# Four levels of a triangular inverse on 32x32 blocks instead of 64x64 blocks

## The chip, the cores and the metric

The kernel runs on one core of a Trainium2 chip. The metric is device time in microseconds (us); smaller is better. A kernel is timed in several runs, of which the median counts; one further execution is recorded by the hardware profiler.

## What is computed

Three layers on x of shape (8, 256, 128): a feed-forward of switched attention heads, a delta-rule attention, and the same feed-forward again. The change touches the delta rule, which works on chunks of 64 rows for 4 heads:

```python
def step(S, xs):
    qc, kc, vc, bc = xs
    kb = kc * bc[:, None]
    A = jnp.tril(kb @ kc.T, -1)
    U = solve_triangular(eye + A, vc * bc[:, None] - kb @ S, lower=True)
    o = qc @ S + jnp.tril(qc @ kc.T) @ U
    return (S + kc.T @ U, o)
```

For each of 8 sequences there are 4 chunks and 4 heads, so 16 unit lower triangular matrices of 64x64 to invert. All arithmetic is fp32.

## The kernel before

A sequence is handled in one turn of the delta phase, in two tiles t of 128 partitions; a tile holds two chunks, one in partitions 0 to 63 and one in 64 to 127. The five engines run five instruction streams, joined by semaphores. Their common order is a list written out by hand, `DELTA_ORDER`: it goes through the 28 groups of the inverse (list `INVERSE`) and puts between them the steps of the scan of the sequence before (S, ws, out, square, gate, turn, residual), of the front of the next one (norms, beta, keys, gates, tq, gram, X0) and of the input of the one after (stats, normalize, xT, conv, silu, proj). The first turn has groups of the feed-forward between its own, and no scan; the last turn has the front of the next feed-forward.

The inverse doubles: X0 is the inverse of the 2x2 blocks on the diagonal, and each level k joins two blocks of size 2^k into one of twice the size. AA holds eye + A, XX the present X and its transpose, for all 8 pairs of tile and head. A level takes, per tile, the group T (AA with X, written to PSUM by TensorE, L1414), its mask on VectorE into TT (L859, multiplied with the mask of the level, `own_mlev`), and the groups U and V (TensorE again, with TT), which give the new transpose and the new X, copied to XX by ScalarE (L1121). Levels 1 to 4 have T, U and V, level 5 has T and V. In every group a matmul is a 64x64 block times 64 columns, for 4 heads and the two chunks, at two positions on the diagonal of the array. Up to and with level 4 all that is not zero in X lies in 32x32 blocks on the diagonal.

TensorE waits in T for the copies of U and V of the level before, in U and V for the mask of T. X0 is made on VectorE (L812 to L814: add the identity, mask, transpose in 32x32 blocks); ahead of the groups stands a semaphore increment `tiles_begun`. The scan on TensorE and VectorE goes S1 (L1425), mask (L826), ws1 (L1431), subtraction (L831), S2, and so on to ws3 and out (L1437, L1441). Behind `out` come the squares and the keys on VectorE, then the normalisation L732 of the input whose transposes are L1462; `tq` is L1476, `turn` L1448, gram L1485 with its mask L802, the input projection L1467. After the inverse: WT (L1385) and Uv (L1395). In the setup GpSimd makes the masks (`masks()`), then expands the first value mix (L682), which feeds L1300, small 32x32 matmuls of the feed-forward on four diagonal positions.

Of the kernel before, what the change touches and what calls it, by code (L numbers as in the profile page):

```python
# [19 lines left out]
ALU = mybir.AluOpType  # L20
# [4 lines left out]
P = 128  # L25
# [177 lines left out]
def build(nc, hid, conv_w, dWq, dWk, dWv, dWb, dWg, norm_w, dWo, fWq, fWk, fWv, fWs, fWd, fWo, out):  # L203
    with ExitStack() as ctx:
        def sb(name, shape, dt=F32):
            return ctx.enter_context(nc.sbuf_tensor(name, shape, dt))
# [68 lines left out]
        dWo_sb = sb("dWo_sb", [P, C])  # L275
        pr = sb("pr", [P, NT, 2 * HD * DK + 2 * HD * DV + HD])
        TT = sb("TT", [P, NT, HD, CH])

# [293 lines left out]
        def _(pool):  # L574
# [37 lines left out]
            def masks():  # L612

                pool.wait_ge(ident_ready, 1)

                def keep(ap, base, pattern, channel):

                    step.link(pool.affine_select(out=ap, in_=ap, compare_op=ALU.is_ge, fill=0.0, base=base, pattern=pattern,
                                                 channel_multiplier=channel))


                step.link(pool.memset(m3[:, :, :], 1.0))
                step.link(pool.memset(m3[0:CH, :, CH:P], 0.0))
                keep(m3[:, 0, :], -1, [[1, P]], -1)
                keep(m3[:, 1, :], 0, [[1, P]], -1)
                for r in (chunk(0), chunk(1)):
                    step.link(pool.tensor_copy(own_m3[r, :, :], m3[r, :, r]))
                    step.link(pool.tensor_copy(own_ident[r, :], ident[r, r]))

                step.link(pool.memset(mhead, 1.0))  # L630
                keep(mhead, 0, [[-DP, HD], [0, DV]], 1)
                keep(mhead, DP - 1, [[DP, HD], [0, DV]], -1)


                for k in range(1, LEVELS):
                    s, mask_k = 1 << k, mlev[:, k - 1, :]
                    halves = mask_k.rearrange("p (n two s) -> p n two s", two=2, s=s)
                    step.link(pool.memset(mask_k, 1.0))
                    step.link(pool.memset(halves[:, :, 1, :], 0.0))
                    keep(halves[:, :, 0, :], -s, [[-2 * s, P // (2 * s)], [0, s]], 1)  # L640
                    keep(halves[:, :, 0, :], 2 * s - 1, [[2 * s, P // (2 * s)], [0, s]], -1)
                step.link(pool.memset(m0, 0.0))
                odd = m0.rearrange("p (n two) -> p n two", two=2)[:, :, 1]
                step.link(pool.affine_select(out=odd, in_=odd, compare_op=ALU.not_equal, fill=1.0, base=0,
                                             pattern=[[-2, P // 2]], channel_multiplier=1))
                for r in (chunk(0), chunk(1)):
                    step.link(pool.tensor_tensor(own_m0[r, :], ident[r, r], m0[r, r], ALU.subtract))
                    step.link(pool.tensor_tensor(own_mlev[r, :, :], ident[r, r].unsqueeze(1).to_broadcast([CH, LEVELS - 1, CH]), mlev[r, :, r],
                                                 ALU.subtract))
                pool.sem_inc(masks_done, 1)  # L650

            def delta_turn(jobs, i, tag, inverse, scan, front, s, part=None, pre=None):
# [46 lines left out]
        def _(dve):  # L699
# [35 lines left out]
            def delta_turn(jobs, i, tag, inverse, scan, front, s, part=None, pre=None):  # L735
# [31 lines left out]
                def front_step(what):  # L767
                    AA, qkp, vb, gn = AA_of[1 - s], qkp_of[1 - s], vb_of[1 - s], gn_of[1 - s]
                    beta = sg[:, :, v_w:v_w + HD]
                    if what == "norms":  # L770

                        if front == 0:
                            moved(dve, jobs, "proj0", i)
                            moved(dve, jobs, "proj1", i)
                        else:
                            for b in (2, 3) if front == 1 else (6, 7):
                                dve.wait_ge(free[b], jobs.begin(b, i) + CREDIT[b])
                        step.link(dve.tensor_tensor(sqs[:, :, :], pr[:, :, 0:qk_w], pr[:, :, 0:qk_w], ALU.mult))
                        step.link(dve.tensor_reduce(ss[:, :, :], sqs[:, :, :].rearrange("p n (g d) -> p n g d", d=DK), X, ALU.add))
                        dve.tensor_scalar(ss[:, :, :], ss[:, :, :], 1e-24, None, ALU.max).then_inc(ss_ready, 1)  # L780
                    elif what == "beta":
                        dve.wait_ge(gexp_ready, front + 1)
                        step.link(dve.tensor_scalar(beta, beta, 0.5, 0.5, ALU.mult, ALU.add))
                    elif what == "keys":

                        dve.wait_ge(rn_ready, front + 1)
                        for w, at, g in ((2, 0, 0), (0, HD * DK, HD)):
                            step.link(dve.tensor_tensor(qkp[:, :, w, :, 0:DK], by_head(pr[:, :, at:at + HD * DK], DK),
                                                        heads_over(rn[:, :, g:g + HD], DK), ALU.mult))
                        dve.tensor_tensor(qkp[:, :, 1, :, 0:DK], qkp[:, :, 0, :, 0:DK], heads_over(beta, DK), ALU.mult).then_inc(qkp_ready, 1)  # L790
                    elif what == "gates":

                        dve.tensor_tensor(by_head(vb[:, :, :], DV), by_head(pr[:, :, qk_w:qk_w + v_w], DV), heads_over(beta, DV), ALU.mult)
                        step.link(dve.scalar_tensor_tensor(gn[:, :, :], sg[:, :, 0:v_w], 1.0, pr[:, :, qk_w + v_w:qk_w + 2 * v_w],
                                                           ALU.add, ALU.mult))
                        step.link(dve.tensor_tensor(by_head(gn[:, :, :], DV), by_head(gn[:, :, :], DV),
                                                    normw[:, :].unsqueeze(1).unsqueeze(1).to_broadcast([P, NT, HD, DV]), ALU.mult))
                    elif what.startswith("gram"):

                        b, g = jobs.bank(what + tag), HD * int(what[4]) + int(what[5])  # L800
                        filled(dve, jobs, what + tag, i)
                        dve.tensor_tensor(AA[:, g, :, :], bank[b][:, 0:2 * CH].rearrange("p (w t) -> p w t", w=2),  # L802
                                          own_m3[:, :, :], ALU.mult).then_inc(free[b], 1)

                    elif what.startswith("X0"):


                        t = int(what[3])
                        at, X0 = AA[:, HD * t:HD * t + HD, 0, :], XX_of[1 - s][:, HD * t:HD * t + HD, :, :]
                        for h in range(HD):  # L810
                            moved(dve, jobs, f"gram{t}{h}{tag}", i)
                        step.link(dve.tensor_tensor(at, at, own_ident.unsqueeze(1).to_broadcast([P, HD, CH]), ALU.add))  # L812
                        step.link(dve.tensor_tensor(X0[:, :, 1, :], at, own_m0.unsqueeze(1).to_broadcast([P, HD, CH]), ALU.mult))
                        dve.transpose(X0[:, :, 0, :], X0[:, :, 1, :]).then_inc(X0_ready, 1)  # L814

                def scan_step(what):
                    gn = gn_of[1 - s]
# [33 lines left out]
                for stage, what in DELTA_ORDER:  # L851
                    if part is not None and what not in part:
                        continue
                    if stage == "inverse" and inverse is not None and what[0] == "T":
# [1 line left out]
                        k, t = what[1:]  # L856
                        job = f"T{k}{t}{tag}"
                        filled(dve, jobs, job, i)
                        dve.tensor_tensor(TT[:, t, :, :], bank[jobs.bank(job)][:, 0:HD * CH].rearrange("p (h t) -> p h t", h=HD),  # L859
                                          own_mlev[:, k - 1, :].unsqueeze(1).to_broadcast([P, HD, CH]),  # L860
                                          ALU.mult).then_inc(free[jobs.bank(job)], 1)
                    elif stage == "scan" and scan is not None:
                        scan_step(what)
                    elif stage == "front" and front is not None:
# [134 lines left out]
        def _(act):  # L999
# [104 lines left out]
            def delta_turn(jobs, i, tag, inverse, scan, front, s, part=None, pre=None):  # L1104
# [9 lines left out]
                for stage, what in DELTA_ORDER:  # L1114
                    if part is not None and what not in part:
                        continue
                    if stage == "inverse" and inverse is not None:
                        if what[0] in ("U", "V") and what != "Uv":

                            (w, k, t), job = what, f"{what[0]}{what[1]}{what[2]}"  # L1120
                            act.activation(XX[:, HD * t:HD * t + HD, 0 if w == "U" else 1, :],  # L1121
                                           out_of(job)[:, 0:HD * CH].rearrange("p (h t) -> p h t", h=HD), ACT.Copy).then_inc(freeing(job), 1)
                        elif what == "WT":
                            for c in range(2):
                                act.activation(WT_by_chunk[:, :, c, :], out_of(f"WT{c}")[:, 0:NT * CH].rearrange("p (n t) -> p n t", n=NT),
# [35 lines left out]
        def _(pe):  # L1161
# [203 lines left out]
            def delta_turn(jobs, i, tag, inverse, scan, front, s, part=None, pre=None):  # L1365
# [10 lines left out]
                def inverse_step(what):  # L1376
# [21 lines left out]
                    else:  # L1398
# [9 lines left out]
                        o = out_of(f"{w}{k}{t}")  # L1408
                        pe.sem_inc(tiles_begun, 1)
                        for h in range(HD):  # L1410
                            for r in (chunk(0), chunk(1)):
                                a, xx, n = AA[r, HD * t + h, 0, :], XX[r, HD * t + h, :, :], TT[r, t, h, :]
                                left, right = {"T": (a, xx[:, 0, :]), "U": (xx[:, 1, :], n), "V": (n, xx[:, 1, :])}[w]
                                last = pe.matmul(o[r, CH * h:CH * h + CH], left, right, start=True, stop=True)  # L1414
                        done(last, f"{w}{k}{t}")

# [110 lines left out]
```

## Time and profile before

| | us |
|---|---|
| median of 3 runs | 1038.53 (1033.77 to 1042.74) |
| the profiled execution | 1041.02 |
| its span on the core | 1039.3 |
| TensorE matmul busy | 944.3 (91%) |
| TensorE weight load busy | 743.1 (72%) |
| VectorE busy | 720.6 (69%) |
| ScalarE busy | 521.1 (50%) |
| GpSimd busy | 214.9 (21%) |
| mean granted TensorE clock | 0.954 |

The chain of work that ended last belongs to TensorE for 77% of the span and to VectorE for 11%; the inverse's groups (L1414) are 9% of it. In the profile PE is TensorE's matmuls, PEld its weight loads, DVE VectorE, ACT ScalarE, POOL GpSimd. An fp32 matmul of the program stands in the trace as two weight loads and two matmuls. The ends of matmuls are modelled, and their time includes the way through the array, so a matmul's own length says little of the pace: that is read from the starts of a series. The delta phase lies between 398 and 652 us.

### The profile page before, as it was taken

The page shows a single profiled execution, that of the slowest core. Times are in us where ns is not written, and L with a number is a line of the kernel's source. Part 1 is how long each engine was busy: PE and PEld are TensorE (multiplying, and loading weights), DVE is VectorE, ACT ScalarE, POOL GpSimd, SP SyncE. Part 2 cuts the span into 40 slices and gives each one's busy share as a digit, 9 for nine tenths or more (in the row PEclk, how much of TensorE's full clock was granted, in tenths as well). Part 3 has the DMA queues.
Part 4 walks back from the last instruction along what each step waited for, and adds up shares of the span by engine and source line. Part 5 has one row for each costly group of instructions (what it writes and reads, how often), then busy time and mean ns, then how long its engine had stood idle before and what let it go on. Part 6 is the DMA issues. An engine that isn't in the chain of part 4 may idle for free.

```text
span 1039.3 us, 37950 instructions
## 1 busy us (share of the span) xinstructions
PE 944.3 (91%) x16714; PEld 743.1 (72%) x16714; DVE 720.6 (69%) x1441; ACT 521.1 (50%) x1104; POOL 214.9 (21%) x245
## 2 busy tenths in 40 slices
PE   4699999999999887999999988799999999999984
PEld 2577878777777655777777767567778787787763
DVE  4878888878887744566656546468878888788711
ACT  2255665656656443343334333145756656666551
POOL 7302121321213213112222100011221213212122
PEclk9799999999999898999999989589999999999996
DMA  5010101101011000000000001001101011010101
GB/s 125 14 20 10 22 13 21 25 8 22 14 20 24 7 2 7 3 3 3 3 3 3 3 3 22 1 3 23 25 10 22 10 21 27 8 22 14 20 3 46
DMA packets 46274, 17.00 MB, mean 16 GB/s; under 512 B 36769, under 2 KB 46113, under 8 KB 46113
## 3 DMA queue, kind: packets, MB, share of 16 engines
q1 hardware_dynamic: 45296, 14.19, 7.1%
q8 instruction: 134, 2.20, 0.9%
q10 hardware_dynamic: 816, 0.39, 0.2%
q14 instruction: 28, 0.22, 0.1%
HBM read 3.04 MB, written 1.05 MB: 4 GB/s over the span
## 4 chain that ended last, share of the span: by engine, by line
PE 77%; DVE 11%; issue 5%; ACT 4%; POOL 2%; DMA 1%; SPq 0%; POOLq 0%; DVEq 0%; ACTq 0%
PE bank L1259 11%; PE bank L1414 9%; PE bank L1241 9%; PE bank L1300 7%; PE bank L1264 5%; PE bank L1230 4%; PE bank L1221 4%; PE bank L1319 3%; PE bank L1327 3%; PE bank L1214 3%; PE bank L1223 2%; PE bank L1222 2%; PE bank L1243 2%; DVE negm L918 2%; PE bank L1209 2%
## 5 line engine op out<-in xcount | busy, mean ns | idle before, releaser
L918 DVE TENSOR_REDUCE negm<-bank 128x2 f32<-128x512 f32 x256 | 164.2, 683 | 35.3 <-PE bank L1230 31.8
L1032 ACT ACTIVATE PT<-bank 128x512 f32<-128x512 f32 x256 | 137.7, 611 | 57.5 <-PE bank L1243 57.0
L689 POOL TENSOR_TENSOR bdo<-maskP,own 128x512 f32<-128x512 f32 x64 | 89.9, 1437 | 297.3 <-DMA maskP<-maskT 297.3
L1259 PE MATMUL bank<-PT,v 128*32 128x256 f32 x2048 | 133.2, 402 | 5.1 <-ACT PT L1032 4.5
L912 DVE TENSOR_TENSOR qkl<-bank,qkh 128x512 fp32r<-128x512 f32 x128 | 86.2, 683 | 58.0 <-ACT qkh L1045 57.9
L1045 ACT ACTIVATE qkh<-bank 128x512 fp32r<-128x512 f32 x128 | 75.5, 602 | 87.2 <-PE bank L1223 85.2
L1259 PEld LDWEIGHTS bank<-PT,v 128*32 128x32 f32 x2048 | 91.1, 168 | 37.0 <-issue 19.9
L1038 ACT ACTIVATE attn<-bank 128x256 f32<-128x256 f32 x128 | 70.5, 658 | 84.8 <-PE bank L1259 84.8
L682 POOL TENSOR_TENSOR bdv<-mixT,own_pair 128x256 f32<-128x256 f32 x64 | 46.9, 767 | 236.8 <-DVE mixT L907 236.8
L1221 PE MATMUL bank<-xTh,Wh 128*128 128x256 f32 x256 | 90.1, 352 | 2.2 <-DVE qkl L912 1.9
L1300 PE MATMUL bank<-pvT,bdv 32*32 32x64 f32 x4096 | 74.0, 221 | 3.6 <-issue 3.3
L1241 PE MATMUL bank<-qkh 64*128 64x256 f32 x512 | 63.0, 320 | 13.0 <-ACT PT L1032 9.9
L1223 PE MATMUL bank<-xTh,Wl 128*128 128x256 f32 x256 | 74.4, 291 | 0.0
L1222 PE MATMUL bank<-xTl,Wh 128*128 128x256 f32 x256 | 74.3, 290 | 0.0
L1300 PEld LDWEIGHTS bank<-pvT,bdv 32*32 32x32 f32 x4096 | 63.6, 108 | 13.7 <-issue 7.5
L1230 PE MATMUL bank<-qkh 64*128 64x256 f32 x512 | 63.2, 318 | 9.8 <-DVE negm L918 9.7
L1069 ACT ACTIVATE vm<-bank 128x512 f32<-128x512 f32 x64 | 38.3, 598 | 59.3 <-PE bank L1300 59.3
L1264 PE MATMUL bank<-PT,ones 128*32 128x256 f32 x1024 | 67.5, 379 | 0.0
L1230 PEld LDWEIGHTS bank<-qkh 64*128 64x128 f32 x512 | 47.4, 193 | 27.2 <-issue 22.6
L1099 ACT ACTIVATE yT<-bank 64x256 f32<-64x256 f32 x128 | 51.5, 403 | 29.5 <-PE bank L1319 28.4
L1241 PEld LDWEIGHTS bank<-qkh 64*128 64x128 f32 x512 | 41.9, 185 | 31.6 <-issue 14.5
L1221 PEld LDWEIGHTS bank<-xTh,Wh 128*128 128x128 f32 x256 | 50.3, 196 | 18.6 <-issue 4.9
(213 smaller groups left out, 1875.4 us busy)
## 6 DMA issues: line engine op xcount, KB each, us to landing
pvT<-pv SPq DMA_DIRECT2D x256, 32.0 KB
maskP<-maskT SPq DMA_DIRECT2D x64, 32.0 KB, 1.9
x<-L_attn_hidden_states SPq DMA_DIRECT2D x1, 896.0 KB, 8.8
out<-x SPq DMA_DIRECT2D x1, 896.0 KB, 4.8
bdv<-L_ffn_Wq SPq DMA_DIRECT2D x1, 512.0 KB, 4.7
bdv<-L_ffn_Wk SPq DMA_DIRECT2D x1, 512.0 KB, 6.6
bdv<-L_ffn_Wv ACTq DMA_DIRECT2D x1, 256.0 KB, 5.3
bdv<-L_ffn_Wo SPq DMA_DIRECT2D x1, 256.0 KB, 7.2
```

The source lines that it names most:

```text
L689: pool.tensor_tensor(bdo[:, j:j + 8, :, :], maskP[:, :, j:j + 8].rearrange("p e l -> p l e").unsqueeze(2).to_broadcast([P, 8, 8, E]), own4 ...
L918: dve.tensor_reduce(negm[:, :, DH * (h % 2) + h // 2], bank[b][:, :].rearrange("p (n j) -> p n j", n=NT), X, ALU.max, negate=True).then_in ...
L1032: act.activation(PT[:, slot + a, :, :], read(f"ST{c}{a}")[:, :].rearrange("p (t i) -> p t i", t=NT), ACT.Exp, scale=DH ** -0.5).then_inc(f ...
L1221: pe.matmul(oa, Wh[:, h, :], xTh[:, :], start=True, stop=False)
L1222: pe.matmul(oa, Wh[:, h, :], xTl[:, :], start=False, stop=False)
L1223: last = pe.matmul(oa, Wl[:, h, :], xTh[:, :], start=False, stop=True)
L1230: last = [pe.matmul(o[a][:, L * t:L * t + L], qkh[heads(a), c, 0, P * t:P * t + P], qkh[heads(a), c, 1, :], start=True, stop=True) for a i ...
L1241: pe.matmul(o[a][:, L * t:L * t + L], keys[heads(a), c, 1, P * t:P * t + P], queries[heads(a), c, 0, :], start=keys is qkh and queries is ...
L1259: last = pe.matmul(o[32 * j:32 * j + 32, L * half:L * half + L], v[:, 32 * half:32 * half + 32, H * tj + h], PT[:, h % 8, tj, :], start=(t ...
L1264: last = pe.matmul(sums[32 * j:32 * j + 32, 0:L], ones[:, g, :], PT[:, (GH * g + j) % 8, tj, :], start=(g == 0 and tj == 0), stop=(g == NG ...
L1300: last = pe.matmul(o[r, DH * k:DH * k + DH], mix_rows[r, 8 * j + k, :, :].rearrange("p m h -> p (m h)"), pvT[r, 8 * j + k, :], start=True, ...
L1414: last = pe.matmul(o[r, CH * h:CH * h + CH], left, right, start=True, stop=True)
```

## The change

Levels 1 to 4 work on the 32x32 blocks alone: a group is, for 4 heads and four quarters of the partitions, a 32x32 block times 32 columns, each quarter on its own diagonal position. X, its transpose and T are stored with 32 columns in place of 64 for these levels (TC lies over TT). The T mask and the copies then handle 128x128 elements in place of 128x256. At the end of level 4 the copies spread each block to its side of 64 columns, by two copies with a factor of 0 or 1 per partition (`own_side`). X0 gets one more addition that folds the two sides together, and its transpose is half as wide. The setup makes the two new masks on GpSimd, by five fills and four copies. Level 5 is as before.

```diff
+        TC = TT[:, 0, :, :].rearrange("p h (t c) -> p t h c", t=NT)
+        own_lev = sb("own_lev", [P, LEVELS - 2, 32])
+        own_side = sb("own_side", [P, 2])
...
+                step.link(pool.memset(own_side[:, :], 0.0))
+                for q in range(NQ):
+                    step.link(pool.tensor_copy(own_lev[quarter(q), :, :], own_mlev[quarter(q), 0:LEVELS - 2, quarter(q % 2)]))
+                    step.link(pool.memset(own_side[quarter(q), q % 2:q % 2 + 1], 1.0))
...
-                        dve.transpose(X0[:, :, 0, :], X0[:, :, 1, :]).then_inc(X0_ready, 1)
+                        step.link(dve.tensor_tensor(X0[:, :, 1, 0:32], X0[:, :, 1, 0:32], X0[:, :, 1, 32:CH], ALU.add))
+                        dve.transpose(X0[:, :, 0, 0:32], X0[:, :, 1, 0:32]).then_inc(X0_ready, 1)
...
+                        if k < LEVELS - 1:
+                            dve.tensor_tensor(TC[:, t, :, :], o[:, 0:HD * 32].rearrange("p (h t) -> p h t", h=HD),
+                                              own_lev[:, k - 1, :].unsqueeze(1).to_broadcast([P, HD, 32]), ALU.mult).then_inc(free[jobs.bank(job)], 1)
...
+                            elif k < LEVELS - 2:
+                                act.activation(to[:, :, 0:32], o[:, 0:HD * 32].rearrange("p (h t) -> p h t", h=HD), ACT.Copy).then_inc(freeing(job), 1)
+                            else:
+                                for side in range(2):
+                                    last = act.activation(to[:, :, 32 * side:32 * side + 32], o[:, 0:HD * 32].rearrange("p (h t) -> p h t", h=HD),
+                                                          ACT.Copy, scale=own_side[:, side:side + 1])
+                                last.then_inc(freeing(job), 1)
...
                         for h in range(HD):
+                            if k < LEVELS - 1:
+                                for q in range(NQ):
+                                    r = quarter(q)
+                                    a, xx, n = AA[r, HD * t + h, 0, quarter(q % 2)], XX[r, HD * t + h, :, 0:32], TC[r, t, h, :]
+                                    left, right = {"T": (a, xx[:, 0, :]), "U": (xx[:, 1, :], n), "V": (n, xx[:, 1, :])}[w]
+                                    last = pe.matmul(o[r, 32 * h:32 * h + 32], left, right, start=True, stop=True)
+                                continue
```

## Rows read from the trace of the kernel before

**Rows 1.** Windows of one turn: length, busy us (instructions) of PE, PEld, DVE, ACT, POOL, clock, DMA.
```profile
494.50:502.00 7.50, 7.48 (x158) 6.05 (x154) 4.37 (x15) 2.23 (x6) 2.62 (x1) 1.00 0.01 2
502.00:507.50 5.50, 4.80 (x122) 4.06 (x120) 4.00 (x19) 2.09 (x6) 2.75 (x3) 1.00 0.01 4
507.50:513.80 6.30, 6.17 (x118) 4.90 (x120) 4.37 (x13) 3.15 (x8) 0.01 (x1) 1.00 0.01 3
513.80:517.00 3.20, 2.71 (x74) 2.21 (x69) 3.08 (x9) 1.38 (x4) 0.00 (x0) 1.00 0.00 0
```

**Rows 2.** Timeline, weight loads of three groups: start, length, instructions, [idle before <-releaser].
```profile
496.88 0.55 PEld L1414 LDWEIGHTS bank<-aT,TT 64*64 64x64 f32 x16 [0.17 <-issue]
...
497.49 0.29 PEld L1425 LDWEIGHTS bank<-bdo,odd_h 64*128 64x128 f32 x2
...
503.93 0.55 PEld L1414 LDWEIGHTS bank<-aT,TT 64*64 64x64 f32 x16
...
504.40 0.55 PEld L1414 LDWEIGHTS bank<-TT,aT 64*64 64x64 f32 x16
```

**Rows 3.** Timeline, bursts of matmuls of six shapes (weights' rows*columns, moving rows x columns).
```profile
254.06 1.10 PE L1300 MATMUL bank<-pvT,bdv 32*32 32x64 f32 x64
...
492.15 0.46 PE L1385 MATMUL bank<-odd_l,odd_h 64*32 64x64 f32 x32 [0.53 <-issue]
...
493.39 1.12 PE L1395 MATMUL bank<-odd_l 64*64 64x32 f32 x32
...
494.34 1.13 PE L1414 MATMUL bank<-aT,bdv 64*64 64x64 f32 x32
...
507.52 0.44 PE L1462 MATMUL bank<-ident,xn 128*128 128x128 f32 x2 [0.44 <-DVE xn L732]
...
508.68 0.87 PE L1476 MATMUL bank<-ident,odd_h 128*128 128x128 f32 x6
```

**Rows 4.** Groups by line: count, busy us, mean ns of one matmul, idle before.
```profile
L1300 PE MATMUL bank<-pvT,bdv 32*32 32x64 f32 x4096 | 74.0, 221 | 3.6 <-issue 3.3 <-ACT vm L1069 0.3
```

**Rows 5.** Timeline, scan steps S1, mask, ws1, subtraction, and the start of out.
```profile
495.40 0.48 PE L1425 MATMUL bank<-bdo,odd_h 64*128 64x128 f32 x2
...
496.01 0.28 DVE L826 TENSOR_TENSOR PT<-bank,self_f 128x128 f32<-128x128 f32 x1
...
496.52 0.43 PE L1431 MATMUL bank<-PT,bdo 128*64 128x128 f32 x2
...
496.99 0.29 DVE L831 TENSOR_TENSOR bdo<-bdo,bank 64x128 f32<-64x128 f32 x1 [0.70 <-PE bank L1431]
...
502.15 0.44 PE L1437 MATMUL bank<-PT,odd_l 128*64 128x128 f32 x4
```

**Rows 6.** Timeline, the end of X0_0, the gram masks, the gram matmuls behind them.
```profile
516.31 0.45 DVE L814 STREAM_TRANSPOSE odd_l<-odd_l 128x256 f32<-128x256 f32 x1
...
516.68 0.45 DVE L802 TENSOR_TENSOR odd_h<-bank,self_f 128x128 f32<-128x128 f32 x2
...
516.99 0.63 PE L1485 MATMUL bank<-odd_l 32*64 32x128 f32 x8 [0.33 <-DVE odd_h L802]
```

**Rows 7.** Timeline: two narrow copies in a row; the last mask and V51.
```profile
492.71 0.45 ACT L1125 ACTIVATE bdo<-bank 128x128 f32<-128x128 f32 x2 [0.66 <-PE bank L1385]
...
520.36 0.39 DVE L859 TENSOR_TENSOR TT<-bank,self_f 128x256 f32<-128x256 f32 x1
...
520.89 0.30 PE L1414 MATMUL bank<-aT,TT 64*64 64x64 f32 x3
```

**Rows 8.** Windows of 1 us in the last turn, columns as in rows 1.
```profile
641.00:642.00 1.00, 0.00 (x0) 0.00 (x0) 0.97 (x4) 0.00 (x0) 0.00 (x0) 1.00 0.34 48
...
644.00:645.00 1.00, 1.00 (x25) 1.00 (x24) 0.58 (x1) 0.59 (x2) 0.00 (x0) 0.50 0.08 12
```

**Rows 9.** Timeline of GpSimd in the setup: the first value mix.
```profile
34.53 2.89 POOL L682 TENSOR_TENSOR bdv<-mixT,own_pair 128x256 f32<-128x256 f32 x4 [1.82 <-DVE mixT L907]
```

**Rows 10.** Chain of waits in the last turn: start, length, piece.
```profile
617.71 1.05 PE bank L1414 x16
```

More of the change, by code:

```diff
@@ L858, in delta_turn @@
                         filled(dve, jobs, job, i)
-                        dve.tensor_tensor(TT[:, t, :, :], bank[jobs.bank(job)][:, 0:HD * CH].rearrange("p (h t) -> p h t", h=HD),
-                                          own_mlev[:, k - 1, :].unsqueeze(1).to_broadcast([P, HD, CH]),
-                                          ALU.mult).then_inc(free[jobs.bank(job)], 1)
+                        o = bank[jobs.bank(job)]
+                        if k < LEVELS - 1:
+                            dve.tensor_tensor(TC[:, t, :, :], o[:, 0:HD * 32].rearrange("p (h t) -> p h t", h=HD),
+                                              own_lev[:, k - 1, :].unsqueeze(1).to_broadcast([P, HD, 32]), ALU.mult).then_inc(free[jobs.bank(job)], 1)
+                        else:
+                            dve.tensor_tensor(TT[:, t, :, :], o[:, 0:HD * CH].rearrange("p (h t) -> p h t", h=HD),
+                                              own_mlev[:, k - 1, :].unsqueeze(1).to_broadcast([P, HD, CH]),
+                                              ALU.mult).then_inc(free[jobs.bank(job)], 1)
                     elif stage == "scan" and scan is not None:
@@ L1120, in delta_turn @@
                             (w, k, t), job = what, f"{what[0]}{what[1]}{what[2]}"
-                            act.activation(XX[:, HD * t:HD * t + HD, 0 if w == "U" else 1, :],
-                                           out_of(job)[:, 0:HD * CH].rearrange("p (h t) -> p h t", h=HD), ACT.Copy).then_inc(freeing(job), 1)
+                            to, o = XX[:, HD * t:HD * t + HD, 0 if w == "U" else 1, :], out_of(job)
+                            if k == LEVELS - 1:
+                                act.activation(to, o[:, 0:HD * CH].rearrange("p (h t) -> p h t", h=HD), ACT.Copy).then_inc(freeing(job), 1)
+                            elif k < LEVELS - 2:
+                                act.activation(to[:, :, 0:32], o[:, 0:HD * 32].rearrange("p (h t) -> p h t", h=HD), ACT.Copy).then_inc(freeing(job), 1)
+                            else:
+                                for side in range(2):
+                                    last = act.activation(to[:, :, 32 * side:32 * side + 32], o[:, 0:HD * 32].rearrange("p (h t) -> p h t", h=HD),
+                                                          ACT.Copy, scale=own_side[:, side:side + 1])
+                                last.then_inc(freeing(job), 1)
                         elif what == "WT":
@@ L1410, in inverse_step @@
                         for h in range(HD):
+                            if k < LEVELS - 1:
[5 more added lines that the diff above has]
+                                continue
                             for r in (chunk(0), chunk(1)):
                                 a, xx, n = AA[r, HD * t + h, 0, :], XX[r, HD * t + h, :, :], TT[r, t, h, :]
-                                left, right = {"T": (a, xx[:, 0, :]), "U": (xx[:, 1, :], n), "V": (n, xx[:, 1, :])}[w]
+                                left, right = {"T": (a, xx[:, 0, :]), "V": (n, xx[:, 1, :])}[w]
                                 last = pe.matmul(o[r, CH * h:CH * h + CH], left, right, start=True, stop=True)
```

## The prediction

> **What bounds the kernel now.** I read the table of stages first, then the timeline of one delta turn. The delta phase runs from 398 to 652 us of the span. Its middle turns are nearly equal, 30.0 us each; I walk the one around 494 to 521 us. The stages show TensorE (PE) busy for 7.48 of 7.50 us, then 4.80 of 5.50, 6.17 of 6.30 and 2.71 of 3.20, always at full clock [rows 1]. So PE sets the pace in the first and third stage, and in the two others something else does: there PE waits for VectorE (DVE). The first matmul at 507.52 waits for the normalisation [rows 3], and the one at 516.99 for the gram masks behind X0 [rows 6].
>
> A turn has 28 groups of the inverse (one T, U or V of one level and one tile); 24 belong to the first four levels. A group is 8 matmuls of the program, 16 in the trace, as every fp32 matmul is two passes there. Two groups back to back start 0.47 us apart; where a matmul of another tile shape follows, it starts 0.61 us on [rows 2], so a change of shape costs about 0.14 us.
>
> **The change part by part.** *PE groups.* Before, a group is 4 heads x 2 passes = 8 rounds on two positions. After, it is 8 rounds again, on four positions, with half the weight columns and half the moving columns. All depends on how long a round is. From a burst's length less one matmul's 0.22 us [rows 4], over one matmul fewer than its count [rows 3]: 64 weight and 64 moving columns, (1.13-0.22)/31 x 2 = 59 ns; 64 weight and 32 moving (L1395), 58 ns; 32 weight and 64 moving (L1300), (1.10-0.22)/63 x 4 = 56 ns. 128 by 128 (L1476 against L1462), (0.87-0.44)/4 = 108 ns. So a round follows the larger of the two counts, some 0.85 ns a column, with weights loaded behind the running matmul. No row has both at 32. The low end for it is 31 ns, four times the 7.9 ns at which L1385 sends its matmuls ((0.46-0.22)/31); the high end is 56 ns, should a round be fixed below 64 columns. I take 32 ns, since halving 108 gave 56 to 59. A group then takes 0.26 instead of 0.47 us, and its result is there 0.45 instead of 0.68 us after its start.
>
> The Trainium skill (TensorEngine Tiling (Array Packing), section Performance Considerations) speaks against this: every matmul has an overhead that makes a short free dimension as slow as a longer one, so no tiling factor should be taken from a small dimension. By that rule a round stays as it is and the time is that of rival 2; the rows with one side at 32 columns agree with it as well as with mine.
>
> *First stage.* It is also a chain of scan steps: S, its mask L826, ws, its subtraction L831, S. From S to ws I add 0.48 (matmul), 0.04, 0.28 (L826) and 0.14 for the hand-over from DVE to PE (520.89-520.75 [rows 7]), 0.94 us; from ws to the next S 0.43+0.04+0.29 and 0.21 (497.49 less the end of L831 [rows 2, 5]), 0.97 us. S1 itself waits for DVE now and stays; T10 behind Uv, a change of shape for 0.14, lies under that wait. Three such pairs are 5.73 us, and the norms on DVE, which stand between the second mask and the second subtraction, add an estimated 0.35. So `out` starts some 6.1 us after S1; now it is 502.15-495.40 = 6.75 [rows 5]. Nine groups at 0.21 less would be 1.9 us; only about 0.65 comes through.
>
> *Second stage.* From `out` to 507.52 the chain is DVE work that is not touched. The gain is 0. PE finishes its five groups sooner and stands still some 1.6 us instead of 0.4.
>
> *Third stage.* U30 to T41 are six groups. U30 needs no longer wait for its mask, which takes 0.28 (as L826 on 128x128 [rows 5]) in place of 0.39 (L859 [rows 7]): 0.1. U30, V30, U31 and V31 save 0.21 each, T40's result comes 0.23 sooner: 1.07. Against it stand 0.17 that the transposes at `turn` then wait for the gate on DVE (two masks shorter, else unchanged), and 0.1 that T40's mask waits for the gram masks ahead of it. Left: 0.9 us.
>
> *Fourth stage.* DVE's own chain: two masks save 0.13 each. X0 gets one more operation: about 0.29 and a 0.04 hand-over to itself, from the 128x128 sizes, while the half transpose saves about 0.15 of the 0.37 from L814 to L802 [rows 6]; +0.18. Together -0.08.
>
> *End of the turn.* V41's copy becomes two, 0.45 us as the pair L1125 has it [rows 7]; its result comes 0.23 sooner, so T51 behind it loses nothing. T50 now follows a group of another shape, +0.14, also behind that copy. X0_1 stands on DVE between the two masks of level 5, and V51 starts 0.14 behind the second [rows 7], so it has no cover: +0.18.
>
> A middle turn gains 0.65+0.9+0.08-0.18 = 1.45 us; six of them 8.7. In the first turn the early levels lie behind the output matmuls that wait for GpSimd and ScalarE; only the eight groups after them count, 1.2. In the last turn the groups stand among PE work, partly at half clock, where one takes 1.05 us and more [rows 10]; there I estimate 3 for its 24, half of what 24 x 0.21 and the doubled ones would give. Sum: -13.
>
> *Setup.* Nine small operations on GpSimd, chained: five fills at 0.2 and four copies at 0.35, 2.4 us, from rows of its setup. It idles 1.82 us before the first value mix [rows 9], and 0.6 us late there is about what its next wait absorbs: 0. At worst, with copies at 0.75, 1.9 us.
>
> *The clock.* This price falls due if the groups do get shorter. From 641 to 642 PE did nothing, at a granted clock still 1.00; from 644 to 645 it was busy throughout, at 0.50 [rows 8]. That is 1.2 GHz in place of 2.4. Other long pauses of the delta phase end the same way; the pauses of 0.4 us that the middle turns have now do not. The change makes two wide pauses in each middle turn: 1.6 us ahead of 507.5, and some 1.8 us in pieces among U40, U41 and gram12, where DVE is the pace. A spell at half speed costs about 1 us each in the third stage and at the turn's end (rounds doubled over some 3 us, less what falls into waits). If half of the 12 pauses bring one, +6. Both ends: 0 and +12.
>
> The sum is -13+6 = -7 against the profiled execution's 1041.0 (span 1039.3 and 1.7 around it), 1034. That execution is 2.5 above the median of the runs, so -7 from 1038.5 gives 1031.5; I forecast 1032.
>
> **The rivals.** *1, rounds as I say, and no spell at half clock:* 1038.5-13 = 1026, at best 1022 if the last turn gives more. For it: the new pauses are shorter than the one in rows 8. Against it: there are twelve, and the second kind comes in a stretch where PE would be busy for less than half of the time.
>
> *2, a round stays at 56 ns* (its length is fixed, or PE cannot send more): a group saves only 0.02, the masks T some 0.25 a turn, X0_1 and the shape changes (behind Uv, and at T50) give it back: -2, 1036. For it: with 64 weight columns, 32 moving ones were no quicker than 64 [rows 3].
>
> *3, slower: PE sends the doubled count of instructions too slowly.* A group has 32 matmuls and 32 weight loads now. Its place is every group, and it decides from 0.47/32 = 14.7 ns a matmul. At 20 ns a group takes 0.64, +0.17 x 24 x 0.6 (the share where PE is the pace) = 2.4 us a turn, eight turns +19: 1057. For it: L1385's 7.9 ns is one burst after a pause; in the long run L1300 shows 14 [rows 3]. Against: 14 is the length of its 64-column rounds.
> The Trainium skill (TensorE: Matmul & The Clock Gate, section Part 1: The HAM clock gate (the "warmup" mystery)) has a floor of about 25 ns from start to start however small a matmul is; if it held across positions, 32 of them would take 0.8 us and this rival would win. The rows of L1300 and L1385 show less, so it stays the least likely.
>
> **How the numbers follow.** Mine (short rounds, some spells at half clock) 0.42, with its own range 1027 to 1039; rival 1 0.20; rival 2 0.28; rival 3 0.10. Faster by over 1%, about what a measurement of this kernel can tell from no change, means under 1028: rival 1, and a quarter of mine: 0.31. Slower by over 1%: rival 3, 0.10. The rest, 0.59, is within 1%. The range leaves out rival 3 and a little below rival 1: 1022 to 1044 (rival 2 with the late setup and both shape changes in full).
>
> **What would show it.** In the profile after: a group of the first four levels with 32 matmuls, starting the next 0.26 us later where nothing waits (0.45: rival 2; over 0.5: rival 3). `out` some 0.6 us earlier after S1. PE still for about 1.6 us ahead of the normalised input's transposes. The granted clock of the middle turns under 1.00 (at 1.00: rival 1). V51 waiting for DVE. I would be wrong in another way if weight loads of four positions do not run side by side at 32 columns, or if the earlier finish of one engine puts DVE's masks in another order of waits than I walked.

## Result and the profile after

The changed kernel takes 1081.76 us (median; 1079.29 to 1083.22) against 1038.53: 1.039 times the time before, 95% interval 1.036 to 1.042. The forecast was 1032, at most 1044; the change is slower by 43 us.

The page of the changed kernel: its span, the line of engines (busy us, share, instructions), the clock in 40 slices, and the queue that brings instructions (packets, MB, share).

```profile
span 1079.5 us, 44151 instructions
...
PE 969.9 (90%) x19786; PEld 757.9 (70%) x19786; DVE 716.9 (66%) x1457; ACT 518.8 (48%) x1136; POOL 216.0 (20%) x254
...
PEclk9799999999999986675567657759999999999996
...
q8 instruction: 158, 2.59, 1.0%
```

Before, the span was 1039.3, PE had 16714 matmuls and q8 moved 134 packets, 2.20 MB. The mean granted clock fell from 0.954 to 0.878, and the clock's line shows where: in the middle slices, the delta phase. The weights WT of its last turn now start at 693.12 instead of 651.26, so 42 of the 43 us lie ahead of there. WT of one turn follows WT of the turn before 34.0 to 37.6 us later; it was 29.0 to 30.3. So the six middle turns lose 4.0 to 7.6 us each, 35 us in all. The first turn's WT starts 7.3 later (439.13 instead of 431.84), of which 1.7 are there already ahead of the delta phase; the last turn gains 0.7 (39.21 instead of 39.94).

Windows of about three turns, columns as in [rows 1] (length; busy us and instructions of PE, PEld, DVE, ACT, POOL; clock; DMA):

```profile
494.00:524.00 30.00, 27.59 (x774) 20.27 (x774) 13.64 (x51) 9.30 (x28) 3.06 (x2) 0.61 0.02 4
524.00:554.00 30.00, 27.45 (x825) 20.93 (x821) 14.29 (x46) 9.92 (x30) 2.32 (x2) 0.61 0.01 3
554.00:584.00 30.00, 27.51 (x851) 20.96 (x852) 16.80 (x60) 10.45 (x33) 5.38 (x3) 0.67 0.02 4
```

The windows of [rows 1] all stood at clock 1.00. PE is as busy as it was, DVE does less in the same time, and the clock is 0.61 to 0.67. The timeline at the head of one turn shows a second thing (start, length, instructions, [idle before <-releaser]):

```profile
512.52 0.64 PE L1439 MATMUL bank<-aT,bdv 32*32 32x32 f32 x50
514.23 0.32 PE L1439 MATMUL bank<-aT,bdv 32*32 32x32 f32 x14 [1.07 <-issue]
514.48 0.48 PE L1455 MATMUL bank<-bdo,odd_h 64*128 64x128 f32 x2
514.90 0.45 PE L1439 MATMUL bank<-TT,aT 32*32 32x32 f32 x32
515.35 0.43 PE L1461 MATMUL bank<-PT,bdo 128*64 128x128 f32 x2
515.71 0.65 PE L1439 MATMUL bank<-aT,TT 32*32 32x32 f32 x32
```

L1439 is the new 32x32 group. At 514.90 a group runs as forecast: 32 matmuls in 0.45 us, (0.45-0.2)/31 = 8 ns each, and the next shape starts 0.45 behind (0.61 in [rows 2]). But the pair of groups at 512.52 breaks off after 50 of its 64 matmuls, and PE stands for 1.07 us with no semaphore to wait for ("issue"). At 515.71 a group is 0.65 long: half clock. The waits of PE between 400 and 700 us (us in total, times, longest):

```profile
PE bank L1439 <- issue: 18.0, 22, 1.8
PE bank L1407 <- issue: 4.2, 8, 0.5
```

Of these only the second line, the weights WT, stood in the kernel before (L1385 there, 0.53 at 492.15 [rows 3]). In the first turn two stops of the feed-forward (L1341) take 3.5 us together; before, one took 0.9. And windows of 3 us from the same turn, columns as above:

```profile
512.00:515.00 3.00, 1.93 (x99) 1.62 (x99) 0.80 (x3) 0.46 (x2) 0.00 (x0) 1.00 0.00 0
515.00:518.00 3.00, 3.00 (x102) 2.25 (x101) 1.43 (x5) 1.13 (x4) 0.00 (x0) 0.62 0.03 5
518.00:521.00 3.00, 3.00 (x101) 2.35 (x100) 1.40 (x7) 0.29 (x2) 2.51 (x1) 0.50 0.02 5
530.00:533.00 3.00, 3.00 (x73) 2.25 (x72) 2.40 (x7) 1.65 (x4) 0.00 (x0) 0.50 0.03 5
```

The clock falls right behind the stop, and 15 us later, in a window that PE works through without a gap, it is still at 0.50. The other falls look alike: the trace's record of the clock has eleven between 430 and 660 us, and each begins during a stop of L1439 or at most 2.3 us behind one; the spells at 0.50 last 3.4 to 30.7 us. So there were two suspects: what holds the clock down, and what stops PE inside a group.

### The profile page after: what moved, and what is told of

Same layout as the page of the kernel before. It is cut to its first block, busy times and chain, and to the rows that moved or that the text cites. A ratio compares the mean times of both kernels' runs of the same rounds, so it can differ in the third digit from the quotient of the medians.

```text
span 1079.5 us, 44151 instructions
## 1 busy us (share of the span) xinstructions
PE 969.9 (90%) x19786; PEld 757.9 (70%) x19786; DVE 716.9 (66%) x1457; ACT 518.8 (48%) x1136; POOL 216.0 (20%) x254
## 3 DMA queue, kind: packets, MB, share of 16 engines
q8 instruction: 158, 2.59, 1.0%
## 4 chain that ended last, share of the span: by engine, by line
PE 77%; DVE 9%; issue 6%; ACT 4%; POOL 2%; DMA 0%; SPq 0%; POOLq 0%; DVEq 0%; ACTq 0%
PE bank L1281 11%; PE bank L1263 8%; PE bank L1439 7%; PE bank L1322 6%; PE bank L1286 4%; PE bank L1252 4%; PE bank L1243 4%; PE bank L1341 3%; PE bank L1349 3%; PE bank L1236 3%; PE bank L1245 2%; PE bank L1244 2%; PE bank L1444 2%; PE bank L1265 2%; DVE negm L931 2%
## 5 line engine op out<-in xcount | busy, mean ns | idle before, releaser
L1281 PE MATMUL bank<-PT,v 128*32 128x256 f32 x2048 | 130.7, 396 | 5.3 <-ACT PT L1045 4.7
```

What stands on the lines that cost most here:

```text
L1281: last = pe.matmul(o[32 * j:32 * j + 32, L * half:L * half + L], v[:, 32 * half:32 * half + 32, H * tj + h], PT[:, h % 8, tj, :], start=(t ...
```

## The experiments

Three theories. **P**: pauses of PE lower the clock, as the prediction had it. **C**: the clock follows the columns that stream, and short groups have too few. **I**: PE gets its instructions too late, as a group has 32 matmuls and 32 loads instead of 16 and 16. The kernel before, timed beside these runs, took 1038.67 to 1040.14 us. The quoted expectations use the letters as here. The edits are given in short form.

**Twice the columns** (e1_wide): each 32x32 matmul streams its 32 columns twice.

```
-  pe.matmul(o[r, 32*h : 32*h+32], left, right)
+  pe.matmul(o[r, 64*h : 64*h+64] as (2, 32), left, right broadcast to (32, 2, 32))
```

> The changed kernel, in which every matmul of the 32x32 groups streams its 32 columns twice (64 moving columns, the second copy unused): same number of instructions, round 56 instead of 32 ns. Theory P (the clock falls because PE stands still too often and too long): the longer groups fill the pauses, granted clock of the middle turns 0.95 or more, time 1030 to 1045. Theory C (the clock follows the columns that stream, not the time that PE is at work): the same here, 1030 to 1045. Theory I (the doubled count of instructions stops PE about once or twice a turn for 1 us, whatever the clock): stops stay as many as in the changed kernel, some 20, time 1050 to 1060 even at full clock.

Measured: 1077.49 us, ratio 1.039 [1.032, 1.045]. A window, the timeline of one interrupted and one whole group, and the waits of L1439:

```profile
524.00:554.00 30.00, 25.35 (x880) 19.56 (x874) 15.79 (x52) 10.28 (x33) 2.28 (x2) 0.94 0.02 3
```

```profile
499.84 0.30 PE L1439 MATMUL bank<-TT,odd_l 32*32 32x64 f32 x5 [0.22 <-issue]
501.83 1.06 PE L1439 MATMUL bank<-TT,odd_l 32*32 32x64 f32 x27 [1.69 <-issue]
...
514.51 0.65 PE L1439 MATMUL bank<-TT,aT 32*32 32x64 f32 x32
```

```profile
PE bank L1439 <- issue: 22.2, 32, 1.7
```

The clock is nearly back, the time is not. So stops with little of the low clock cost about as much as the whole change, which speaks for I. The clock's eight falls between 430 and 630 us again come at most 2.4 us behind a stop, but no spell lasts longer than 6.8 us.

**Filling the pauses** (e2_fill): matmuls of no use where the prediction saw pauses.

```
   if what == "xT":
+      2 matmuls of 384 columns, then the wait for xn_ready
   ...
+  one matmul of 512 columns ahead of gram12
```

> The changed kernel with matmuls of no use in the two pauses of a turn: two of 384 columns ahead of the wait for the normalised input, one of 512 columns ahead of gram12; the groups are as in the changed kernel. P: the clock comes back, over 0.85 in the middle turns, time 1045 to 1065 (the stops of PE remain). C: the groups hold the clock down as before, 0.60 to 0.70, time 1082 to 1095.

Measured: 1091.05, ratio 1.050 [1.044, 1.056]; clock 0.897 over the run, 0.72 to 0.89 in the windows from 494 to 584 us, 20.0 us of stops in L1439. The clock rises a little and the filling costs more than that brings. Two things move at once here, so it weighs little; the 1045 to 1065 us that P expected did not come.

**Half the columns in the kernel before** (e3_half_columns): 64x64 weights, 16 matmuls a group, but 32 of 64 columns.

```
-  pe.matmul(o[r, 64*h : 64*h+64], left, right)
+  m = 64 if level 5 else 32
+  pe.matmul(o[r, 64*h : 64*h+m], left, right[:, 0:m])    # masks and copies read those 32 twice
```

> The kernel before, in which the groups of levels 1 to 4 stream 32 of the 64 moving columns (the copies and masks read these 32 twice, so half of each block is left out of the computation and its numbers mean nothing). Rounds stay at 58 ns by the 64 weight columns, and the number of instructions and the pauses stay as before. P: clock 1.00 in the middle turns, time within 1% of before. C: clock of the middle turns down to 0.6 to 0.8, time 1060 or more.

Measured: 1116.86, ratio 1.076 [1.071, 1.081], with the instruction count of before (37950). Windows:

```profile
494.00:524.00 30.00, 29.42 (x452) 23.55 (x450) 12.80 (x40) 9.29 (x25) 1.16 (x1) 0.61 0.01 2
524.00:554.00 30.00, 30.00 (x424) 25.45 (x422) 15.40 (x51) 7.52 (x20) 4.22 (x3) 0.50 0.01 2
474.50:480.50 6.00, 5.95 (x148) 4.73 (x149) 1.72 (x7) 2.37 (x7) 0.00 (x0) 1.00 0.01 3
```

PE is busy for all of 30.00 us and the clock is 0.50 throughout. At half clock PE has more to do, so that alone could be an effect of the low clock. The last window shows what comes ahead of a fall: at full clock PE is busy for 5.95 of 6.00 us, and from 480.68 the clock is down for 34 us. No pause does this; the columns do. C is shown as a cause by itself, in a kernel with neither stops in its groups nor more instructions.

**Half the levels** (e4_two_levels): the change for levels 1 and 2 only (`k <= 2` in place of `k < LEVELS - 1`, on all engines).

> The change for levels 1 and 2 alone (spread to 64 columns at the end of level 2; levels 3 to 5 as before). P: pauses come only behind 12 of the 24 groups, the pause ahead of gram12 and most of the one ahead of the normalised input go; clock 0.9 or more, time 1035 to 1048. C: half of the loss, about 1060. I: half of the stops, some 10 us, about 1045 to 1050.

Measured: 1075.76, ratio 1.036 [1.031, 1.041]; the clock of the windows from 494 to 584 us is 0.73 to 0.84. Half of the groups brings nearly all of the loss, so it doesn't grow evenly with their number. The stops have not halved either: 5.8 us in the narrow groups and 6.8 in Uv (L1418), the group of short matmuls behind WT.

**More instructions without more columns** (e5_more_instructions): the kernel before with 16 semaphore increments more a group, four ahead of each of 4 heads. The expectation says 32; the trace counts 3072 (L1413), which is 24 groups x 8 turns x 16, half of the change's extra instructions.

```
   for h in range(HD):
+      if k < LEVELS - 1:
+          for _ in range(4): pe.sem_inc(tiles_begun, 1)
```

> The kernel before, whole, with 32 semaphore increments more on PE in each group of levels 1 to 4 (four behind each head's start); columns, weights, masks and copies as before, so nothing pauses or streams less. If PE stops because its instructions don't come fast enough (I): 1050 to 1075 us at a clock of about 0.95, with 15 to 30 us of PE idle that is ascribed to issue between 400 and 700 us (the kernel before has about 7) and about 158 instruction packets instead of 134. If the loss of the change comes from the clock alone (C, P): 1035 to 1045 us, issue idle about 7. If the increments themselves hold PE up, the groups of 0.47 us get longer evenly and no stops of a microsecond show.

Measured: 1395.45, ratio 1.343 [1.340, 1.347]. It tells nothing of the supply: the increments hold PE up themselves. The time comes to (1395-1040)/3072 = 116 ns each, some of which may be the lower clock (0.778 over the run). A group lasts over 2 us, which the timeline shows:

```profile
507.04 2.20 PE L1417 MATMUL bank<-aT,TT 64*64 64x64 f32 x16
509.60 2.29 PE L1417 MATMUL bank<-TT,aT 64*64 64x64 f32 x16 [0.37 <-issue]
```

**The other engines' part alone** (e6_other_engines): PE's groups as 16 matmuls of 64x64 weights and 64 columns again; masks, copies and X0 as changed. The setup is too, except that four fills with 0.01 stand in place of its four copies; what this computes is not the inverse.

> The change with its PE groups turned back into 16 matmuls of 64x64 weights and 64 columns (the 32 columns read twice), so what is left of the change is the work of the other engines: narrow masks and copies, the addition in X0, the two copies of level 4. The masks hold 0.01 instead of blocks, and what it computes is not the inverse. By I (PE's instruction supply is what costs, apart from the clock) the count is as before, the stops go, and the other engines' part shows alone: 1030 to 1040 us, clock about 0.95. If the other engines' part carries some of the loss (X0 later, copies doubled): 1045 to 1055 us with no stops.

Measured: 1039.66, ratio 1.001 [0.999, 1.003], clock 0.954. What the change does on DVE, ACT and GpSimd is worth nothing either way. The loss is PE's alone.

**Half the matmuls, all the columns** (e7_half_the_matmuls): the wide form of e1_wide, one matmul for two heads.

```
-  for h in range(4):  matmul of (2, 32) columns per position
+  for h in (0, 2):    matmul of (4, 32) columns per position
```

> The wide form of the change (64 columns a head) with half of its 32x32 matmuls: one matmul of 128 columns a position serves two heads, so a group of levels 1 to 4 has 16 matmuls as in the kernel before, on the same four positions and with the same columns in all as the wide form. The odd heads' own blocks are left out. By I the stops go (issue idle 7 to 10 us between 400 and 700 us) and with them 25 to 40 us of the wide form's 1077: 1035 to 1052 us. By P (pauses behind short groups) it stays at 1065 to 1080 us, with stops or without.

Measured: 1041.47, ratio 1.002 [0.999, 1.005]. Window, group and waits:

```profile
524.00:554.00 30.00, 27.99 (x628) 19.47 (x620) 18.54 (x67) 11.24 (x35) 5.38 (x3) 1.00 0.01 3
```

```profile
500.32 0.64 PE L1440 MATMUL bank<-TT,aT 32*32 32x128 f32 x16
```

```profile
PE bank L1440 <- issue: 0.7, 3, 0.2
```

This is the cleanest pair of the study. Positions, size of the weights, columns in all, masks and copies are those of e1_wide, and a whole group has the same length, 0.64 against 0.65 us. Only the number of matmuls is halved, and with it that of the weight loads. Stops in the groups go from 22.2 to 0.7 us, the clock to 1.00, and the time falls by 1077.5-1041.5 = 36 us. That the number of instructions costs this is shown; the stops are 21.5 of the 36 us, and how the rest divides is not. That PE waits for their supply is read from the trace below, under e11.

**Half the matmuls, the change's columns** (e8_half_the_matmuls_narrow): as the last, with (2, 32) columns for two heads, so 256 columns a position as in the change.

> The change with half of its matmuls and all of its columns: one 32x32 matmul of 64 columns writes the places of two heads, so a group of levels 1 to 4 has 16 matmuls (as the kernel before) and each of the four positions streams 256 columns a group (as the change; the kernel before and the last run with half the matmuls stream 512). Odd heads' own blocks are left out. By C (the clock follows the columns that a position streams) the stops go, but the middle turns still show a clock of 0.6 to 0.8, and the time is 1055 to 1085 us. If the low clock of the change came from its stops or its pauses, it is back near 0.95 here, and the groups of 0.3 us bring 1020 to 1035 us.

Measured: 1050.87, ratio 1.009 [1.005, 1.013]. Windows, and three lines of the timeline (S1, `out`, the transposes of the normalised input):

```profile
494.00:524.00 30.00, 25.70 (x615) 18.28 (x614) 17.97 (x65) 11.18 (x35) 5.38 (x3) 0.90 0.01 3
554.00:584.00 30.00, 28.29 (x501) 19.77 (x498) 13.79 (x50) 8.94 (x28) 5.38 (x3) 0.61 0.01 2
```

```profile
498.82 0.48 PE L1457 MATMUL bank<-bdo,odd_h 64*128 64x128 f32 x2 [0.21 <-DVEq L829]
...
504.66 0.44 PE L1469 MATMUL bank<-PT,odd_l 128*64 128x128 f32 x4 [0.28 <-DVEq L841]
...
510.19 0.44 PE L1494 MATMUL bank<-ident,xn 128*128 128x128 f32 x2 [1.26 <-DVE xn L739]
```

```profile
508.00:511.00 3.00, 1.70 (x56) 1.09 (x51) 2.83 (x11) 0.62 (x2) 1.78 (x1) 1.00 0.02 5
511.00:514.00 3.00, 3.00 (x41) 2.17 (x40) 1.92 (x6) 1.81 (x6) 0.00 (x0) 0.50 0.00 0
```

Stops in the groups are 1.2 us, and still the clock falls, to 0.61 in one turn. Here C and P are not told apart. Three of the falls (449.55, 510.99, 541.71) come 0.8 to 1.1 us behind a wait of 1.26 us for the normalised input, the very pause that the prediction named; in e7 this wait is 0.62 us and no fall follows. The longest spell, 27 us from 565.61, has no such pause ahead of it, which speaks for C. Together they cost 9 us against the run before, not 40. The four runs together, in us:

| | as many matmuls as before | twice as many |
|---|---|---|
| 512 columns a position and group | 1041.5 (e7) | 1077.5 (e1) |
| 256 columns | 1050.9 (e8) | 1081.8 (the change) |

Twice the matmuls cost 36 or 31 us; half the columns cost 9 or 4, of which the 4 is not clear of the noise (both runs of that column stand at a ratio of 1.039). The number of matmuls is the larger cause.

**One level** (e9_one_level): `k <= 1`.

> The change at level 1 alone; levels 2 to 4 as before, nothing left out. A quarter of the extra matmuls and of the missing columns. If the loss grows with the dose: 1045 to 1052 us (a quarter of 43 us and a little more, as two levels already cost 37 us), clock about 0.94, issue idle 10 to 15 us between 400 and 700 us. If there is a point from which the loss sets in at once: 1036 to 1042 us below it, or 1065 to 1080 us above it.

Measured: 1064.25, ratio 1.023 [1.020, 1.025]: more than the 1045 to 1052 of an even dose, and less than all. Two windows and one group:

```profile
434.00:464.00 30.00, 27.13 (x709) 21.33 (x705) 18.47 (x65) 12.03 (x35) 5.39 (x3) 1.00 0.01 3
464.00:494.00 30.00, 27.89 (x587) 22.25 (x588) 13.87 (x50) 10.27 (x29) 5.38 (x3) 0.72 0.01 3
```

```profile
504.20 0.37 PE L1440 MATMUL bank<-aT,bdv 32*32 32x32 f32 x18
505.46 0.62 PE L1440 MATMUL bank<-aT,bdv 32*32 32x32 f32 x46 [0.89 <-issue]
```

Stops in level 1's groups are only 4.0 us here, with 2.8 more in Uv and the wide groups, so most of these 24 us are turns at low clock: 30.8 and 31.2 us from WT to WT in two turns at 1.00, 35.2 to 36.2 in three others. In two of the three the clock goes down right behind a stop: at 506.98 behind the one above, at 469.44 behind one of 1.20 us that ended at 468.99. The third fall (575.25) has no stop over 0.3 us in the 6 us ahead of it. Why a quarter of the change is enough to keep the clock down for 14 to 17 us, neither C nor I says; it stays open.

**Only the last turn** (e10_last_turn): all four levels changed, in the eighth turn alone.

> The change in the last of the eight turns of the inverse alone, nothing left out; there PE stands idle for masks (2.08 us at 642.17 and 0.76 at 650.06 in the trace of before), so it can spend less on columns and instructions, and 384 extra matmuls are an eighth of the change's. If every turn of the change loses alike: an eighth of 43 us, so 1042 to 1048 us. If the loss needs a PE that is busy all the time, the turn ends about 2 us sooner by its shorter chain of groups and masks: 1034 to 1039 us, better than both kernels by a little.

Measured: 1040.87, ratio 1.001 [0.998, 1.004]. WT of that turn starts 38.86 us behind the WT before it (611.96 to 650.82) against 39.94 in the kernel before, with 2.7 us of stops in it. Its waits, and two groups back to back at full clock:

```profile
PE bank L1447 <- issue: 2.7, 4, 1.3
```

```profile
628.94 0.45 PE L1447 MATMUL bank<-aT,TT 32*32 32x32 f32 x32
629.21 0.48 PE L1447 MATMUL bank<-TT,aT 32*32 32x32 f32 x32
```

Even where PE has time to spare, the groups bring only 1.1 us, which don't show at the end. No version here beats the kernel before.

**Where the stops lie** (e11_shifted): the change with 20 more instructions of PE in the setup.

```
   def setup_first():
+      for _ in range(20): pe.sem_inc(tiles_begun, 1)
```

> The change, whole, with 20 semaphore increments ahead of PE's first instruction in the setup, so that every later instruction of PE lies 20 places further on in its program. In the change PE stops in the first pair of groups of each turn after 53, 51, 50, 48, 47 and 45 of the 64 matmuls. If the stops lie at fixed places of the program (each 256 instructions, a 16 KB packet), a load and a matmul being two instructions, they come about 10 matmuls sooner: after some 43, 41, 40, 38, 37 and 35. If instead PE outruns its supply after a burst of some 50 short matmuls, wherever the burst lies, they stay at 45 to 53. The time stays within 10 us of 1082 in both cases.

Measured, one execution: 1071.92. The first stop of three turns in the change, then of the same turns here:

```profile
475.39 0.64 PE L1439 MATMUL bank<-odd_l,odd_h 32*32 32x32 f32 x51
477.37 0.32 PE L1439 MATMUL bank<-odd_l,odd_h 32*32 32x32 f32 x13 [1.35 <-issue]
...
550.15 0.62 PE L1439 MATMUL bank<-odd_l,odd_h 32*32 32x32 f32 x48
551.86 0.33 PE L1439 MATMUL bank<-odd_l,odd_h 32*32 32x32 f32 x16 [1.09 <-issue]
```

```profile
473.43 0.57 PE L1441 MATMUL bank<-odd_l,odd_h 32*32 32x32 f32 x42
474.86 0.38 PE L1441 MATMUL bank<-odd_l,odd_h 32*32 32x32 f32 x22 [0.86 <-issue]
...
507.83 0.55 PE L1441 MATMUL bank<-aT,bdv 32*32 32x32 f32 x40
509.27 0.39 PE L1441 MATMUL bank<-aT,bdv 32*32 32x32 f32 x24 [0.88 <-issue]
...
542.06 0.54 PE L1441 MATMUL bank<-odd_l,odd_h 32*32 32x32 f32 x39
543.47 0.40 PE L1441 MATMUL bank<-odd_l,odd_h 32*32 32x32 f32 x25 [0.87 <-issue]
```

After 51, 50 (at 512.52, shown above) and 48 matmuls in the change, after 42, 40 and 39 here: 9 or 10 sooner, which are the 20 instructions. So the stops lie at fixed places of PE's program and not behind a burst of a certain length. Whether the 10 us are an effect of the shift, a single execution does not settle.

Counting in the traces tells which places, and what PE waits for there. PE's records (loads, matmuls, semaphore instructions) number 34468 in the kernel before and 40612 in the change, which is 134 and 158 packets of 256, and 164 more in both. Numbered in order of their starts, the groups' 19 stops over 0.3 us in the change end at place 193 or 194 of a block of 256 in 15 cases, and the other four at most 16 places ahead of there; all 21 in e1 and all 16 here end at 193 or 194. Each of these that ends at 193 or 194 does so 2.15 to 2.93 us behind the start of the last packet on q8, the queue of instructions. For the stop that ends at 514.23 that packet started at 511.87 (82 GB/s in the last column):

```profile
511.80:512.00 0.20, 0.20 (x14) 0.20 (x12) 0.00 (x0) 0.20 (x1) 0.00 (x0) 1.00 0.27 82
```

In none of the thirteen traces do two packets of q8 start less than 3.26 us apart. Between 430 and 650 us a block of 256 takes PE at least 5.1 us in the kernel before and 5.0 in e7, but 3.5 in e1 and 2.8 in the change, stops included. So I holds in its own terms, as far as a trace can tell: PE stands because the next 256 instructions are not there yet.

## Why the prediction was wrong

**What held.** *The round.* A new matmul follows the last after 8 ns, so a round on four positions takes 32 ns as taken, and the group is shorter: with the clock up two groups start 0.27 us apart (628.94 and 629.21 in e10); 0.26 was forecast and 0.47 was before [rows 2]. So rival 2 fell, and here the measurement decides against the rule behind it (the Trainium skill, TensorEngine Tiling (Array Packing), section Performance Considerations). The floor of about 25 ns from start to start (the Trainium skill, TensorE: Matmul & The Clock Gate, section Part 1: The HAM clock gate (the "warmup" mystery)) does not hold across positions, where 8 ns were measured.
*First and second stage.* In e8, at full clock, `out` starts 504.66-498.82 = 5.84 us behind S1; forecast 6.1, before 6.75 [rows 5]. PE then stands 1.26 us for the normalised input; forecast 1.6. So this part of the gain does end in a wait for DVE.
*The other engines.* Narrow masks take 0.29 us, the addition in X0 0.29 and the half transpose 0.31, as taken. The two copies of level 4 take 0.61 to 0.63 and not the 0.45 of the pair in [rows 7]; e6 shows that all of this sums to nothing. The setup was priced at 0; e7, which has it whole, ends at 1.002 of the time before. The third stage and the end of the turn were nowhere seen at full clock for long enough to be read by themselves.

**What failed first: "the doubled count of instructions".** The forecast's sum has no term for it; only rival 3 does. Rival 3 put the danger in the right place and priced the wrong thing. It asked for the pace inside a burst, where 14.7 ns a matmul would decide; the pace is 8 ns and harmless. What the doubled count brings is stops of about a microsecond at fixed places: 18.0 us in the change, 36 us of time between e1 and e7. Its chance was 0.10, and its 1057 was a price of pace.
The sign stood in the trace of before. L1300's matmuls, the only ones there of 32x32 weights, carry "idle 3.6 <-issue 3.3" [rows 4], and I read only their mean. The longest two of these stops, of 0.96 and 1.00 us, end at place 194 of a block as well; the first, in the kernel before:

```profile
264.29 0.97 PE L1300 MATMUL bank<-pvT,bdv 32*32 32x64 f32 x52
266.22 0.41 PE L1300 MATMUL bank<-pvT,bdv 32*32 32x64 f32 x12 [0.96 <-issue]
```

The change's 3072 more matmuls and as many loads brought 24 more packets on q8, 256 instructions each; 2.59 MB/158 is 16.4 KB a packet. The Trainium skill (Runtime: NRT & Kernel Launch, section Instruction fetch mechanics) says that instructions come in 16 KiB blocks of 256, fetched while the engine works, and that crossing from one to the next is mostly hidden. The size and the places under e11 agree with it; hidden it was in e7's groups and in those of the kernel before, and at many crossings of the change not. As I read it, a crossing stays hidden where the block ahead of it lasts clearly longer than the 3.3 us that two packets are apart at the least; e1 against e7 agrees, but the length of a block was not varied by itself.

**What failed second: "The clock".** I priced spells behind twelve new pauses, 0 to +12 us. The clock in the middle turns is 0.61 to 0.67 and not a spell here and there. e3 shows it with no pause at all, PE busy for 30.00 of 30.00 us at 0.50, and 78 us lost. The change halves what each position streams in a group, and that price was missing from the sum and from rival 1. In the change's own groups without the stops (e8) it is +9 us over e7, inside that range, and part of it does come behind the wait for the normalised input that the prediction named. In the change itself that wait is 0.6 us at most, and what the clock falls behind are the stops. With 512 columns (e1) it is back within 6.8 us, with 256 it stays down for up to 30.7. That a stop begins a spell and few columns make it long is read from the order of events in these two traces; it was not tested alone.

**What else the sum had wrong.** The first turn was to gain 1.2 us and lost 5.5; the last was to gain 3 and gained 0.7, or 1.1 where it alone was changed (e10).

The gain of 1.45 us a turn never shows: in e8 two turns with the clock at 0.83 and 0.89 take 30.4 us each, as before, and one with 0.61 takes 35.0. No turn of the whole change ran at full clock throughout, so its size was not measured.

## What to carry to other kernels

Count a change of matmul shape in three numbers: the pace of one group, the instructions that PE works off in a microsecond, and the columns that each array position streams. A denser packing that shortens the first may double the second and halve the third; here those two together cost 43 us net of what the 0.2 us a group brought. Compare the time in which PE works off 256 instructions with the least distance of two instruction packets, 3.26 us here. When a trace already shows idle time ascribed to issue inside a dense burst of small matmuls, ask what it will cost if the change makes all bursts like that one.

## What the runs showed of the hardware that was not expected

PE busy in every microsecond does not keep the clock up: the clock fell behind 5.95 of 6.00 us busy and stayed at 0.50 through 30.00 of 30.00 with 64x64 weights and 32 columns (e3), and was 1.00 in e7 with 27.99 of 30. The stops sit at one and the same place of a block of 256 instructions of PE's program, and 20 instructions in the setup move them by 9 or 10 matmuls, so a harmless edit far away changes where PE stops. A bare semaphore increment on PE cost 116 ns between matmuls (e5), about two rounds of 64x64 weights and 64 columns (59 ns each).
